# The diagonal mask of the layer-1 attention scores: added in PSUM by VectorE instead of by TensorE's mask matmuls

## The diff under test

The matmuls that put the mask into the score banks go; each score matmul opens its own tile. VectorE adds `negd` (bf16, 123 x 4 x 123) to a score tile in PSUM, in place, and then takes the maximum. `own` makes VectorE wait for its own add by a semaphore.

```diff
                         pe.wait_ge(exp_s, 4 * (i - 1) + 2 * q + 2)
-                    for p in range(2):
-                        mm(ps[4 + 2 * q + p][0:L, 0:4 * L], identb[:], negd[:].rearrange("p a l -> p (a l)"),
-                           start=True, stop=False, skip_group_check=True)
                     for a in range(4):
                         for p in range(2):
                             rows = slice(p * DH, (p + 1) * DH)
                             last = mm(ps[4 + 2 * q + p][0:L, a * L:(a + 1) * L], col(qT[i][rows], 4 * q + a),
-                                      col(kT[i][rows], 4 * q + a), start=False, stop=True, skip_group_check=True)
+                                      col(kT[i][rows], 4 * q + a), start=True, stop=True)
                             if a == 3:
                                 last.then_inc(sc4_mm, 1)
...
             def maximum(i, u):
                 dve.wait_ge(sc4_mm, 4 * i + u + 1)
+                sc = ps[4 + u][0:L, 0:4 * L].rearrange("p (a l) -> p a l", a=4)
+                own(V.tensor_tensor(sc, sc, negd[:], ALU.add))
                 V.tensor_reduce(nmax[:, u, :], ps[4 + u][0:L, 0:4 * L].rearrange("p (a l) -> p a l", a=4), AX, ALU.max,
                                 negate=True).then_inc(max_s, 1)
```

## The program it belongs to

```python
scores = jnp.einsum('bhnd,bhmd->bhnm', q, k) * jnp.exp(temperature)
mask = jnp.eye(n, dtype=bool)
mask_value = jnp.finfo(scores.dtype).min
scores = jnp.where(mask, mask_value, scores)
attn = jax.nn.softmax(scores, axis=-1)
out = jnp.einsum('bhnm,bhmd->bhnd', attn, v)
```

## Where the time went without the edit

| | us |
|---|---|
| median of 3 runs (434.1 to 442.09) | 434.67 |
| the profiled execution | 433.15 |
| its span | 431.3 |
| TensorE matmul busy | 323.1 (75%) |
| VectorE busy | 238.4 (55%) |
| ScalarE busy | 204.0 (47%) |
| GpSimd busy | 161.3 (37%) |
| L1363, 32 maxima on VectorE, busy | 19.7 (664 ns each) |

### Profiler output for the unedited kernel

How to read it: one execution, slowest core, us unless ns; L and a number is a source line. 1 busy time by engine, 2 the same in 40 slices (tenths; PEclk the granted TensorE clock), 3 DMA queues, 4 the chain that set the end, 5 groups by cost and what they waited for, 6 DMA issues and landing times.

```text
span 431.3 us, 6867 instructions
## 1 busy us (share of the span) xinstructions
PE 323.1 (75%) x2321; PEld 254.6 (59%) x2322; DVE 238.4 (55%) x629; ACT 204.0 (47%) x570; POOL 161.3 (37%) x200
## 2 busy tenths in 40 slices
PE   0239699688236699996899578999996617989893
PEld 0129699644135555495798557887886503666663
DVE  5995856826933913445576345657655272444542
ACT  1423352275463263247466748887884102334331
POOL 0425730231854530019000304445353014667753
PEclk9999789969755699998899869999999556999998
DMA  8910000000000000000599980045902202122220
GB/s 299 404 28 2 0 1 2 2 1 0 0 0 2 0 0 0 2 0 2 125 158 185 180 102 2 2 170 222 315 2 56 64 1 73 48 62 71 63 57 5
DMA packets 26766, 29.18 MB, mean 68 GB/s; under 512 B 17138, under 2 KB 22229, under 8 KB 26224
## 3 DMA queue, kind: packets, MB, share of 16 engines
q1 hardware_dynamic: 24896, 24.75, 22.0%
q0 software_dynamic: 1840, 4.03, 3.4%
HBM read 21.72 MB, written 7.55 MB: 68 GB/s over the span
## 4 chain that ended last, share of the span: by engine, by line
PE 47%; DVE 21%; ACT 14%; POOL 8%; issue 5%; DMA 3%; POOLq 0%; DVEq 0%; ACTq 0%
PE ps L362 7%; ACT arena L927 6%; PE ps L566 5%; PE ps L722 3%; PE ps L514 3%; PE ps L574 3%; PE ps L537 3%; DMA arena<-rows,take 3%; PE ps L737 3%; ACT arena L786 3%; PE ps L606 2%; POOL rs L1022 2%; DVE arena L1163 2%; DVE st L1125 2%; PE ps L414 2%
## 5 line engine op out<-in xcount | busy, mean ns | idle before, releaser
L362 PE MATMUL ps<-cc,arena 123*123 123x123 f32 (+5 forms) x435 | 70.1, 299 | 59.9 <-ACT arena L786 22.4
L362 PEld LDWEIGHTS ps<-cc,arena 123*123 123x123 f32 (+5 forms) x435 | 55.7, 170 | 89.2 <-issue 46.4
L1080 POOL TENSOR_TENSOR arena<-arena,sums 123x492 f32<-123x492 f32 x32 | 32.2, 1006 | 77.2 <-DVE sums L1368 77.2
L927 ACT ACTIVATE arena<-ps,nmax 123x123 f32<-123x123 f32 x128 | 45.0, 393 | 12.7 <-DVE nmax L1363 12.7
L1016 POOL TENSOR_SCALAR shift<-mv 123x4 f32<-123x4 f32 x20 | 6.8, 341 | 94.6 <-DVE mv L1128 93.7
L786 ACT ACTIVATE arena<-arena,shift,rs 123x128 f32<-123x128 f32 x64 | 26.3, 483 | 19.9 <-POOL shift L1023 19.9
L974 ACT ACTIVATE arena<-ps 128x128 f32<-128x128 f32 x23 | 6.4, 278 | 56.9 <-PE ps L362 56.9
L1092 POOL DMA_INDIRECT arena<-rows,take x23 | 22.6, 984 | 26.7 <-DVE take L1464 20.0
L1102 POOL DMA_INDIRECT out<-arena,give x23 | 23.1, 1006 | 20.8 <-DVE arena L1488 15.1
L927 ACT ACTIVATION_READ_ACCUMULATOR arena<-ps,nmax 123x1 f32 x128 | 30.3, 237 | 0.0
L1479 DVE TENSOR_TENSOR arena<-ps,arena 128x512 f32<-128x512 f32 x23 | 15.9, 692 | 24.1 <-PE ps L722 23.5
(11 more groups left out here) (228 smaller groups left out, 794.3 us busy)
## 6 DMA issues: line engine op xcount, KB each, us to landing
arena<-fw SPq DMA_DIRECT2D x2, 2048.0 KB, 10.4
v_rows<-wb_sb SPq DMA_DIRECT2D x4, 960.0 KB
arena<-v_rows SPq DMA_DIRECT2D x4, 960.0 KB
arena<-fb SPq DMA_DIRECT2D x1, 2560.0 KB, 9.9
wb_sb<-wb SPq DMA_DIRECT2D x1, 2392.0 KB, 14.6
arena<-xT SPq DMA_DIRECT2D x4, 500.0 KB, 7.3
rows<-arena SPq DMA_DIRECT2D x8, 240.0 KB
arena<-wc SPq DMA_DIRECT2D x1, 832.0 KB, 8.4
```

Of the source, the lines that this page charges most:

```text
L362: return nc.tensor.transpose(out, in_, ident[0:p, 0:p])
L927: last = fn(col(es[i % 2][u % 2], 4 * (u // 2) + a), ps[4 + u][0:L, a * L:(a + 1) * L], ACT.Exp, bias=nmax[:, u, a:a + 1], accum_out=sums[ ...
L1080: nc.gpsimd.tensor_tensor(half, half, sums[:, 2 * (i % 2) + 1, u, :, None].to_broadcast([L, 4, L]), ALU.mult).then_inc(es_n, 1)
```

## Timing with the edit

Run time went up by 3.0%.

| | median us | range us | runs |
|---|---|---|---|
| before | 434.63 | 434.1 to 442.09 | 4 |
| after | 446.99 | 446.62 to 447.77 | 4 |

The ratio is 1.0295, with a 95% interval of 1.0264 to 1.0326; by the medians the changed kernel is slower by 12.4 us, where +4.65 us was forecast. One execution before, of 442.09 us, was in a slower state of the chip and is left out of the ratio. The profiled execution took 447.77 us, its span is 445.8 us, 14.5 us more than the span before.

The account below looks back on a forecast made before the run. VectorE was taken to bound each pass at 9.75 us (8.70 work plus 1.05 hole); 5 x 0.55 + 2 x 0.95 = 4.65 us on 434.67 gave 439.3 us, range 434.5 to 447.0.

Parts of the forecast that it names:

- The lower clock as a bad tail only: Layer-1 attention loop: holes over 1 us a pass may get TensorE the lower clock in part; 448 us or more.
- Each add costs 0.70 us: VectorE in the attention loop: four mask adds a pass at 0.70 us each, 2.80 us more, work 8.70 us.
- VectorE can't be packed without holes: VectorE runs in order: the weights copy follows all four maxima, the output copy waits for the weighted sum.
- a plain pass becomes 9.75 us: Attention loop pass, bound by VectorE: 8.70 us of work plus a 1.05 us hole, against 9.20 us before.
- The hole of 1.05 us: VectorE's idle time in each loop pass, while its output copy waits for the weighted sum: put at 1.05 us.
- the hole closing: Output copy waits less, pass falls to VectorE's bare 8.70 us: 3.5 us gained, 431.2 us; no separate chance given.
- +0.95 us for each of two passes with layer statistics: Two loop passes whose layer statistics TensorE now half hides: nothing hidden any more, +0.95 us each.
- +0.55 for each of five plain ones: Five plain attention loop passes, bound by VectorE: from 9.20 to 9.75 us, +0.55 us each.
- The removal takes 1.12 us a pass off the path: Attention loop on TensorE: four mask matmuls go, two hold it 0.56 us, so 1.12 us a pass, all on the path.
- TensorE alone could turn in 8.1 us: Attention loop: without mask matmuls, TensorE's own work would allow a pass of about 8.1 us, against 9.20 before.
- The first scores and the first pass come out even: First scores and first loop pass, at the lower clock with longer mask matmuls: no net change.

## Afterwards

### Why the prediction was near in its sum for VectorE and wrong in the total

The forecast was 439.3 us, in a range of 434.5 to 447.0; 446.99 us was measured, at the very edge. The loss was 12.4 us and not 4.65. A pass is one turn of the attention loop; the seven passes from the second pair's scores on are the first, four plain ones and two with layer statistics.

**The main cause.** VectorE's added work opens a pause of 1.60 to 1.85 us in TensorE in each pass, and behind the longer ones TensorE's granted clock falls from 2.4 to 1.2 GHz for the next 3 to 6 us (the granted clock over the profiled execution was 0.86, before the change 0.89). With short pauses, made by six otherwise useless matmuls a pass, the changed kernel took 438.46 us, +5.0 us on the kernel before instead of +12.4. The six passes behind the first show the split most cleanly, since the kernel before had the full clock there: it took 56.89 us, the changed kernel 68.43, the one with the six matmuls set ahead of the first transposes, which shortens the pauses too, 61.91. So VectorE's chain costs 5.0 us and the clock 6.5 us in these passes. Another 2 us came back in the first pass (12.27 to 10.30 us), where the kernel before, with 12.10, had also been slow; over all seven passes that is 8.5 us, and the two profiled executions differ by 8.4. Set behind the pause, between the last transposes and the weighted sum, the same six matmuls did not help: the pause stayed, the clock fell in three passes of seven, and the kernel took 454.07 us.

**The lower clock as a bad tail only.** This is the step that failed. The prediction said that TensorE might be granted the lower clock in part of the loop, and gave it no term in the sum. It happened in every execution: all four of the changed kernel took 446.6 to 447.8 us, at a granted clock of 0.86 to 0.87. The mis-sized term is that one, 0 us forecast and 6.5 us measured. The prediction's own figures held the pause: a pass of 9.75 us with 8.1 us of work for TensorE leaves it 1.65 us idle, and 1.60 to 1.85 us in one piece were measured. What such a pause does was open in the trace before the change: the matmuls behind pauses of 1.34 and 1.37 us ran as fast as elsewhere, but the scores of the first pass, behind one of 2.54 us, took 2.02 us for 16 matmuls, where later passes took 1.12:

```profile
251.13 1.05 PE L601 MATMUL ps<-negd,identb 123*123 123x492 bf16 x2 [2.54 <-ACT arena L914]
252.11 2.02 PE L606 MATMUL ps<-arena 64*123 64x123 f32 x16
```

"Whether your matmuls stay warm is determined by **your loop nest**", says the Trainium skill (TensorE: Matmul & The Clock Gate, Loop structure matters more than you think). This case agrees as far as order goes: the same six matmuls gave 438.46 us ahead of the last transposes and 454.07 us behind them.

**Each add costs 0.70 us, VectorE can't be packed without holes, a plain pass becomes 9.75 us.** Near. The add took 671 ns and made a unit of add and maximum 1.29 us long, where a maximum alone had taken 0.60. A plain pass at the full clock was 9.88 us (worked out from the changed kernel, and measured with the six matmuls ahead of the first transposes). The split was off, and the two errors partly cancel: VectorE's busy time grew by 2.44 us to 8.34, not by 2.80 to 8.70, as records of back-to-back maxima overlap a little (664 ns long, 0.60 us apart), and its idle time was 1.54 us, not 1.05. The hole of 1.05 us had been put, not worked out, and the other way that the prediction saw, the hole closing for 431.2 us, did not come and lay outside its own range. The Trainium skill (VectorE: DVE Perf Modes, The perf-mode tier table) has an add and a reduction at the same single rate where an operand lies in PSUM; by that rule the two should cost alike, and the trace agrees, 671 ns each.

**+0.95 us for each of two passes with layer statistics, +0.55 for each of five plain ones.** The sum of 4.65 us is near the 5.0 us measured with short pauses (61.91 against 56.89 us for the six passes), but in part by luck: there are four plain passes and not five behind the first; each cost 0.68 us (9.88 for 9.20), and each one with statistics 1.16 us (11.20 for 10.04).

**The removal takes 1.12 us a pass off the path; TensorE alone could turn in 8.1 us.** Too much for the kernel as it stood. With no mask computed anywhere three of the four plain passes took 8.72 to 8.73 us, 0.48 less, and the whole kernel 2.6 us less (430.90 against 433.47), and the largest gain of one pass was in the first (9.48 against 12.10 us). Full TensorE did not mean that TensorE alone set the pass: a wait for VectorE's copy came next. In the changed kernel, where VectorE sets the pass, the mask matmuls put back as wasted work made a plain pass 10.27 us, 0.39 more than 9.88: of the 0.56 us by which two of them delay the first scores, VectorE waits for 0.42 only. Even with adds that cost nothing the change would thus have won some 0.6%.

**The first scores and the first pass come out even.** Near: 12.27 for 12.10 us in the first pass. Ahead of it 1.54 us were lost, 0.58 of them already in front of the first changed instruction; the rest is a longer wait for VectorE's copy of keys behind its new adds (5.35 us for 4.50). Behind the loop the profiled execution lost another 1.25 us; in that stretch 24 unchanged matmuls behind a pause of 1.91 us took 3.56 us, where they took 2.73 before.

**What stays open.** Which pause loses the clock. Of 14 pauses of 1.77 to 1.86 us ahead of the last transposes, in three kernels, 8 did; of 21 pauses of 1.60 us and less, in four kernels, none did. One pause of 1.85 us kept the clock, and with the six matmuls set behind the pause so did all four of 1.78 us. So shortening the pauses takes the loss away, but no run tells for a single pause whether it will make it. Nor does a run separate the pause from the transposes on both sides of it: in the changed kernel it is 3.0 us from the end of the output projection to the weighted sum where the pause is 1.77, and 2.8 us where it is 1.60. The same uncertainty lies in every total: the 24 unchanged matmuls behind the loop, each time behind a pause of 1.91 or 1.92 us, took between 2.73 and 4.97 us in the seven profiles, so differences of 2 us between two kernels can come from there.

### What to carry to other kernels

When work moves from a full TensorE to another engine, draw the new pass and measure the longest pause that it leaves in TensorE: if it is longer than those behind which the same trace still shows the full clock, give the low clock a term in the main sum, weighted by its chance, and not only a place in the tail. A busy time of TensorE that rises while the instruction count falls is the sign to look for. And an engine that is busy for all of a pass is not proof that relief of it shortens the pass by as much: follow the next wait, or leave the work out once and time it.

### What the runs showed of the hardware that was not expected

TensorE's granted clock fell behind pauses of under 2 us, though TensorE was busy for most of each pass (9.40 of 11.17 us in the one with a pause of 1.77 us): 32 matmuls then took 3.28 to 3.55 us instead of 1.99. Adding 1.14 us of bf16 matmuls to each pass ahead of the last transposes took the ratio to the kernel before from 1.0295 to 1.0119. The same pause of 1.77 us had both outcomes within one execution (3.36 and 2.00 us for the matmuls behind it). An add in place in PSUM, f32 with a bf16 operand from SBUF, 123 x 492, took 671 ns, no more than the reduction of the same tile (671 ns).
